# Scales for four row pairs at once, and GpSimd normalising eight pairs behind, in the finishing stage of a transformer block

### What does this kernel compute?

```python
x = x + conv(ln_c(x))           # over the 128 channels at each position
#   x = ln(act); left, right = (x @ W + b) * sigmoid(x @ Wg + bg)
#   out = einsum('bikc,bjkc->bijc', left, right)
#   out = (ln(out) @ Wo + bo) * sigmoid(x @ Wg + bg)
t = tokens(x)
t = t + ffn(ln_t(t))
#   logits = x @ gate_w.T + gate_b; softmax over all 147456 tokens
#   top 8 tokens of each of 64 experts; pooled, two layers, scattered back
```

### Which lines change?

The scales are made for four pairs together: 48 columns, in two halves, the variance and a first root by an integer shift and one correction at one step, a second correction at the next; the power is gone. The records go into slots of four pairs. The product is transposed seven pairs ahead instead of two, and loaded eight ahead; the input has its own load, four ahead. GpSimd normalises both halves of a pair in one instruction, eight pairs behind, into four buffers instead of two; ScalarE's half is gone. The steps after it move back accordingly. The two copies of the found candidates go from VectorE to GpSimd, and the exponentials are written in place.

```diff
+def first_root(pool, y, v, a):
+
+    def then():
+        pool.drain()
+
+    pool.tensor_scalar(y.bitcast(U32), v.bitcast(U32), -0.5, float(0x5F1FFFF9), ALU.mult, ALU.add)
+    then()
+    pool.tensor_tensor(a, y, y, ALU.mult)
+    then()
+    pool.tensor_tensor(a, a, v, ALU.mult)
+    then()
+    pool.tensor_scalar(a, a, -0.703952253, 0.703952253 * 2.38924456, ALU.mult, ALU.add)
+    then()
+    pool.tensor_tensor(y, y, a, ALU.mult)
+    then()
+
+
+def better_root(pool, y, v, a, b):
+
+    def then():
+        pool.drain()
+
+    pool.tensor_tensor(a, y, y, ALU.mult)
+    then()
+    pool.tensor_tensor(a, a, v, ALU.mult)
+    then()
+    pool.tensor_scalar(b, a, 0.375, -1.25, ALU.mult, ALU.add)
+    then()
+    pool.tensor_tensor(b, b, a, ALU.mult)
+    then()
+    pool.tensor_scalar(b, b, 1.0, 1.875, ALU.mult, ALU.add)
+    then()
+    return pool.tensor_tensor(y, y, b, ALU.mult)
...
-def half_scale(pool, st, s, minus_half, done):
...
+def half_variance(pool, st, s):
...
-    pool.tensor_tensor(s[:, 3], s[:, 1], minus_half[:], ALU.pow).then_inc(done, 1)
...
-    LOAD, TURN, WEIGH = 6, 2, 1
-    ADD, RECORD, NORM1, TURN1, LOGITS, SEARCH, PLACES, EXPS = 1, 2, 4, 5, 6, 7, 8, 8
+    LOAD, PRODUCT, LOAD_X, TURN, WEIGH = 8, 7, 4, 2, 1
+    ADD, RECORD, NORM1, TURN1, LOGITS, SEARCH, PLACES, EXPS = 1, 2, 8, 10, 11, 12, 13, 14
+    BATCH = 4
     XN, LOAD_XN = 4, 5
+    X1N = 4
...
-        st = sb("st3", [P, 2, 2, 2, T, 6])
-        small = sb("small3", [P, 4, 5, 4 * T])
-        minus_half = sb("minus_half3", [P, 4 * T])
-        x1n = sb("x1n", [P, 2, 2, T, C])
+        st = sb("st3", [P, 2, 2, BATCH, 2, T, 6])
+        small = sb("small3", [P, 2, 4, 2 * BATCH * 2 * T])
+        x1n = sb("x1n", [P, X1N, 2, T, C])
...
+        def slot(step):
+            return step.k // BATCH % 2
+
+        def columns(step, kind, h):
+
+            at = ((kind * BATCH + step.k % BATCH) * 2 + h) * T
+            return slice(at, at + T)
...
                 after(sp, y_done, pair.number(2 - 2 * U, 2))
+                sp.dma_start(prodT[k][:], prod_pairs[bass.ds(pair.number(), 1)].rearrange("n c h j -> c (n h) j")
+                             ).then_inc(prod_in[k], 16)
+
+            def load_x(pair):
+                k = pair.k
+
                 after(sp, x1_done, pair.number(2 - 2 * U, 2))
-                n = pair.number()
-                sp.dma_start(prodT[k][:], prod_pairs[bass.ds(n, 1)].rearrange("n c h j -> c (n h) j")
-                             ).then_inc(loaded[k], 16)
                 sp.dma_start(xin[:, k].rearrange("p h (t c) -> p (h t) c", t=T),
-                             x_pairs[bass.ds(n, 1)].rearrange("n p h t c -> p (n h t) c")).then_inc(loaded[k], 16)
+                             x_pairs[bass.ds(pair.number(), 1)].rearrange("n p h t c -> p (n h t) c")
+                             ).then_inc(x_in[k], 16)
...
             def residual(pair, h):
                 k = pair.k
                 pool.wait_ge(gated, pair.number(h + 1, 2))
                 if h == 0:
+                    pool.wait_ge(x_in[k], pair.group(U, 1) * 16)
                     after(pool, stored[k], pair.group(U) * 16)
+                    after(pool, x1n_done, pair.number(1 - U))
                 pool.tensor_tensor(x1[:, k, h, :], branch[:, k % 2, h, :], xin[:, k, h, :],
                                    ALU.add).then_inc(x1_done, 1)
 
-            def scales(pair):
-
-                if (pair + TURN).exists():
-                    pool.wait_ge(o_stats, pair.number(2 + 2 * TURN, 2))
-                if (pair - RECORD).exists():
-                    pool.wait_ge(x1_stats, pair.number(2 - 2 * RECORD, 2))
-                after(pool, x1n_done, (pair - NORM1).number())
-                half_scale(pool, st[:, pair.k % 2].rearrange("p a h t s -> p (a h t) s"), small[:, pair.k % 4],
-                           minus_half, scales_done)
+            def x1_normalise(pair):
+
+                seen = pair + RECORD
+                pool.wait_ge(scales_done, seen.group(BATCH, 3))
+                after(pool, x1T_done, pair.number(2 - 2 * X1N, 2))
+                at = slice(columns(seen, 1, 0).start, columns(seen, 1, 1).stop)
+                pool.tensor_tensor(x1n[:, pair.k % X1N].rearrange("p h t c -> p (h t) c"),
+                                   x1[:, pair.k].rearrange("p h (t c) -> p (h t) c", c=C),
+                                   small[:, slot(seen), 3, at].rearrange("p (n o) -> p n o", o=1)
+                                   .broadcast_to([P, 2 * T, C]), ALU.mult).then_inc(x1n_done, 1)
+
+            def variances(step):
+
+                last = step - 1
+                if (last + PRODUCT).exists():
+                    pool.wait_ge(o_stats, (last + PRODUCT).number(2, 2))
+                elif (last + (PRODUCT + 1 - BATCH)).exists():
+                    pool.wait_ge(o_stats, 2 * HALF)
+                if (last - RECORD).exists():
+                    pool.wait_ge(x1_stats, (last - RECORD).number(2, 2))
+                elif (last - (RECORD + BATCH - 1)).exists():
+                    pool.wait_ge(x1_stats, 2 * HALF)
+                s = small[:, slot(last)]
+                half_variance(pool, st[:, slot(last)].rearrange("p a u h t s -> p (a u h t) s"), s)
+                first_root(pool, s[:, 3], s[:, 1], s[:, 0])
+
+            def scales(step):
+
+                s = small[:, slot(step - 2)]
+                better_root(pool, s[:, 3], s[:, 1], s[:, 0], s[:, 2]).then_inc(scales_done, 1)
+                pool.drain()
+
+            def keep_found(pair):
+
+                g, place = pair.group(GROUP), pair.k // GROUP
+                pool.wait_ge(top_found, pair.group(GROUP, 1))
+                pool.tensor_copy(cand_v[:, bass.ds(g, 1), :].rearrange("p g k -> p (g k)"),
+                                 top_v[:, place, :]).then_inc(kept, 1)
+                pool.wait_ge(place_done, pair.group(GROUP, 1))
+                pool.tensor_copy(cand_i[:, bass.ds(g, 1), :].rearrange("p g k -> p (g k)"),
+                                 top_i[:, place, :]).then_inc(kept, 1)
 
             def step(pair):
                 if (pair - ADD).exists():
                     for h in range(2):
                         residual(pair - ADD, h)
                 if (pair - NORM1).exists():
-
-                    after(pool, x1T_done, (pair - NORM1).number(-2, 2))
-                    over_std(pool, pair - NORM1, 1).then_inc(x1n_pool, 1)
-                if (pair + TURN).exists() or (pair - RECORD).exists():
-                    scales(pair)
-
-            steps(pool, step, HALF, U, TURN, first=2)
+                    x1_normalise(pair - NORM1)
+                ended = pair - EXPS
+                if ended.exists() and ended.k % GROUP == GROUP - 1:
+                    keep_found(ended)
+                first = pair - pair.k % BATCH
+                if pair.k % BATCH < 2 and ((first - 1 + PRODUCT).exists() or (first - (RECORD + BATCH)).exists()):
+                    (variances, scales)[pair.k % BATCH](pair)
+
+            steps(pool, step, HALF, U, PRODUCT, first=2, more=8)
...
             def tokens1(pair, h):
-                pe.wait_ge((x1n_done, x1n_pool)[h], pair.number(1))
+                if h == 0:
+                    pe.wait_ge(x1n_done, pair.number(1))
                 after(pe, x1cp_done, pair.number(h, 2))
                 for t in range(T):
-                    last = pe.transpose(ps_t[:, t * P:(t + 1) * P], x1n[:, pair.k % 2, h, t, :], ident[:])
+                    last = pe.transpose(ps_t[:, t * P:(t + 1) * P], x1n[:, pair.k % X1N, h, t, :], ident[:])
                 last.then_inc(x1T_done, 1)
...
-                    for stage, at in ((gate, weigh), (tokens, turn), (product, turn), (tokens1, back)):
+                    for stage, at in ((gate, weigh), (tokens, turn), (product, pair + PRODUCT),
+                                      (tokens1, back)):
...
-            def x1_normalise(pair):
-                act.wait_ge(scales_done, pair.number(1 + RECORD + TURN))
-                after(act, x1T_done, pair.number(-3, 2))
-                s = small[:, (pair.k + RECORD) % 4]
-                for t in range(T):
-                    at = 2 * T + t
-                    last = act.activation(x1n[:, pair.k % 2, 0, t, :], x1[:, pair.k, 0, t * C:(t + 1) * C], ACT.Copy,
-                                          scale=s[:, 3, at:at + 1])
-                last.then_inc(x1n_done, 1)
...
             def bias(pair, h):
-                s = small[:, (pair.k - TURN) % 4]
+                seen = pair - PRODUCT
+                s = small[:, slot(seen), 3, columns(seen, 0, h)]
                 dve.wait_ge(y_done, pair.number(h + 1, 2))
                 if h == 0:
-                    dve.wait_ge(scales_done, pair.number(1))
+                    dve.wait_ge(scales_done, seen.group(BATCH, 3))
                 y = ps_y[h]
                 for t in range(T):
-                    at = h * T + t
```

(91 more changed lines are left out.)

### What does the profiler show before the change?

How to read it: one execution, slowest core, us unless ns; L and a number is a source line. 1 busy time by engine, 2 the same in 40 slices (tenths; PEclk the granted TensorE clock), 3 DMA queues, 4 the chain that set the end, 5 groups by cost and what they waited for, 6 DMA issues and landing times. The chain is left out here.

```text
span 3139.8 us, 76991 instructions
## 1 busy us (share of the span) xinstructions
PE 2777.1 (88%) x17591; PEld 2307.8 (74%) x17591; DVE 2568.4 (82%) x7522; ACT 2089.4 (67%) x4903; POOL 1896.0 (60%) x4090
## 2 busy tenths in 40 slices
PE   6999999999996699999997888888888888888835
PEld 4777777777775699999997777777777777777713
DVE  5999999999995577777776888888898888888952
ACT  5999999999995455555553666666666666666620
POOL 4777777777773000000004888888888888888860
PEclk8999999999998899999999999999999999999957
DMA  4999999999999999999987977777777777777636
GB/s 124 305 318 316 317 315 316 316 316 317 316 317 275 346 356 361 361 358 361 361 330 269 305 228 234 228 233 227 234 227 234 229 232 228 233 227 233 186 126 230
DMA packets 916815, 867.03 MB, mean 276 GB/s; under 512 B 26054, under 2 KB 814028, under 8 KB 904460
## 3 DMA queue, kind: packets, MB, share of 16 engines
q1 hardware_dynamic: 865036, 790.22, 78.8%
q10 hardware_dynamic: 51200, 75.51, 6.4%
q0 software_dynamic: 512, 0.53, 0.1%
HBM read 487.99 MB, written 377.75 MB: 276 GB/s over the span
## 5 line engine op out<-in xcount | busy, mean ns | idle before, releaser
L421 DVE SCALAR_TENSOR_TENSOR stage<-ps_w,mask_T,gates 128x256 f32 (+1 forms) x1152 | 501.9, 479 | 70.1 <-ACT gates L528 55.1
L489 PE MATMUL ps_w<-w_hi,xT_hi 128*128 128x512 f32 x1152 | 506.6, 440 | 0.4 <-DVE xT_lo L408 0.4
L630 DVE TENSOR_TENSOR lo<-raw,hi 128x1152 fp32r<-128x1152 f32 x256 | 336.3, 1355 | 203.7 <-ACT hi L598 118.9
L598 ACT ACTIVATE hi<-raw 128x1152 fp32r (+1 forms) x256 | 304.7, 1241 | 282.1 <-PE ps_p L666 232.0
L301 POOL TENSOR_TENSOR small<-small,minus_half 128x12 f32<-128x12 f32 x196 | 446.5, 2278 | 28.4 <-issue 0.9
L490 PE MATMUL ps_w<-w_lo,xT_hi 128*128 128x512 f32 x1152 | 455.5, 395 | 0.0
L491 PE MATMUL ps_w<-w_hi,xT_lo 128*128 128x512 f32 x1152 | 455.1, 395 | 0.0
L528 ACT ACTIVATE gates<-ps_w 128x256 f32<-128x256 f32 x1152 | 402.8, 381 | 75.5 <-PE ps_w L491 56.8
L662 PE MATMUL ps_p<-hi 128*128 128x384 f32 x1152 | 393.7, 342 | 62.0 <-DVE lo L630 57.7
L793 POOL MEMSET minus_half<- 128x12 f32 x1 | 0.1, 108 | 697.5 <-POOLq L548 697.5
L513 ACT ACTIVATE xn<-xin,small 128x128 f32<-128x128 f32 x960 | 409.0, 490 | 9.8 <-POOL small L456 9.8
(11 more groups left out here) (174 smaller groups left out, 6388.4 us busy)
## 6 DMA issues: line engine op xcount, KB each, us to landing
sides_scratch<-stage SPq DMA_DIRECT2D x144, 1024.0 KB, 7.1
raw<-sides_scratch SPq DMA_DIRECT2D x96, 1536.0 KB, 8.4
xin<-in_x_dram SPq DMA_DIRECT2D x192, 384.0 KB, 4.9
normal_scratch<-xn SPq DMA_DIRECT2D x192, 384.0 KB, 6.7
product_scratch<-prod ACTq DMA_DIRECT2D x128, 576.0 KB, 8.4
prodT<-product_scratch SPq DMA_DIRECT2D x192, 384.0 KB, 4.3
x<-in_x_dram SPq DMA_DIRECT2D x192, 384.0 KB, 4.8
xn<-normal_scratch SPq DMA_DIRECT2D x192, 384.0 KB, 3.8
```

The source lines that it names most:

```text
L421: dve.scalar_tensor_tensor(stage[:, bass.ds(buf, 1), t, :, :, ii // 2, :, ii % 2].rearrange("p b s g c -> p (b s g) c"), ps_w[tile][:, 0:2 ...
L489: pe.matmul(dst[:], hi[:, at], w_hi[:], start=True, stop=False)
```

### How long did it take before?

| | us |
|---|---|
| median of 3 runs (lowest, highest) | 3143.87 (3141.54, 3146.75) |
| profiled execution, its own time | 3141.93 |
| its span | 3139.8 |
| PE busy | 2777.1 (88%) |
| DVE busy | 2568.4 (82%) |
| ACT busy | 2089.4 (67%) |
| POOL busy | 1896.0 (60%) |

### What was expected?

GpSimd bounds the finishing stage at 6.84 us a pair; afterwards PE and DVE, near 5.9 us plus 0.3 us of waits, make 6.2. 3143.9 - 123 gained + 17 for added pipeline steps = 3038 us, range 3003 to 3080.

### Did it help?

Run time went down by 5.3%.

The changed kernel takes 2975.79 us (2971.27 to 2984.2, four runs) against 3145.19 us before: a ratio of 0.9466, interval 0.9443 to 0.9489. The kernel before was timed anew beside each group of runs: it took 3145.19 us here, 3146.21 beside four of the six experiments, and 3141.47 beside the old schedule with the root and the one with half of the rows on ScalarE.

What follows compares the result with a forecast made beforehand.

Steps and rivals of the forecast that it cites:

- GpSimd drop below the other two engines: Finishing stage: GpSimd, setting the pace at 6.84 us a pair, falls to 5.7 us and the floor passes to PE and DVE.
- 5.7 us a pair for GpSimd: Finishing stage, GpSimd afterwards: additions 1.96 us, normalisation 1.6, scales 1.6, two copies and the pause before the additions 0.5.
- The scales with the variance: GpSimd, finishing stage: 16 operations on 48 columns, 6.5 us for four pairs, so 1.6 us instead of 2.28 plus 1.06 plus drains.
- the normalisation: GpSimd, finishing stage: both halves normalised in one instruction, 1.6 us a pair, against 0.83 for one half before.
- 5.90 us of TensorE's: Finishing stage: PE's floor per pair, from its busy share before, 172.67/200 x 6.84 = 5.90 us.
- 5.90 us of VectorE's busy time a pair: Finishing stage: DVE's floor per pair, 6.14 us less 0.24 us for the copy, so 5.9 us.
- each would wait for the other: Finishing stage, PE and DVE: waits within a step and 1.8 us searches in two steps of four add 0.3 us a pair.
- The added steps: Pipeline of the finishing stage: five more steps at head, six at tail, partly filled, some 1.5 us each, cost 17 us.
- The feared loads: Way to no gain: product load, issued one step ahead of its transpose, lands late and holds PE 0.7 us a pair.
- small operations of nearer 0.6 us each with their drain: GpSimd, other half of the way to no gain: with late loads, the pair stays at 6.85 us and the kernel takes 3160 us.

### Why the kernel got faster than was forecast

The forecast was 3038 us, and the changed kernel took 2975.8.

**The main cause.** In the finishing stage GpSimd set the pace with its own work, 6.83 us a pair, and a third of that was one power of -0.5 on 12 columns (2.28 us). With the power replaced by a single small operation, and nothing else changed, the kernel took 2981.9 us instead of 3146.2, and GpSimd, which had waited for no other engine, then waited 151 us in 800 for VectorE. That kernel leaves the exact root out. The changed kernel replaces the power by eleven small operations on 48 columns for four pairs: 0.23 to 0.29 us each and 0.15 us of drain, 4.5 us in all, so 1.1 us a pair.

**Root and batch belong together.** The same eleven operations for one pair at a time made the kernel slower, 3431.9 us against 3141.5, since an operation on 12 columns takes 213 ns and one on 48 takes 287, with the same drain of 0.15 us. The batch with the power kept took 3045.3 us, which is 101 of the 169 us gained. The power itself gains little from a batch, because it costs 160 ns a column (2278 ns on 12 columns, 8036 on 48). The batch saved in the five operations of the variance instead, which with their stops went from 1.56 to 0.45 us a pair; the power gave 0.27 us, and the half of the normalisation that came from ScalarE took 0.65 us back.

That the forecast had GpSimd drop below the other two engines was right. It estimated 5.7 us a pair for GpSimd; its own work and pauses came to 5.1 (800 us less 84.0 and 17.5 us of waits for VectorE, over 138 pairs). The scales with the variance were put at 1.6 us and took 1.54, the normalisation at 1.6 and took 1.47.

The Trainium skill, GPSIMD Engine Reference, section 3.1 (Elementwise, side by side cycle accounting), gives about 2.6 cycles an element for an addition of two tensors and a fixed dispatch cost for each instruction. At the 1.2 GHz of its Specifications that is, as an estimate, 2.2 ns. This case agrees: from 213 ns on 12 columns and 1002 ns on 384 an operation on two tensors costs (1002 - 213)/372 = 2.1 ns a column, so that on 12 columns some 190 of the 213 ns are fixed.

**The pace afterwards: the step that failed.** The forecast took 5.90 us of TensorE's and 5.90 us of VectorE's busy time a pair, added 0.3 us because each would wait for the other, and came to 6.2 us. Measured were 5.80 us in the steady stretch (138 pairs in 800 us) and 5.84 over the stage, so 189 us were gained there and not 123. Both terms were too large. The busy time itself shrank: TensorE's from 5.90 to 195.64/200 x 5.80 = 5.67 us, VectorE's from 5.90 (without the copy) to 5.70. For TensorE the cause is the stop in each pair, 117 waits for the normalised rows in 117 pairs. The kernel before, TensorE's transposes in order of time, behind a stop and without one:

```profile
2200.98 0.49 PE L841 MATMUL ps_o<-ident,prodT 128*128 128x128 f32 x3
2202.39 0.54 PE L863 MATMUL ps_t<-ident,x1n 128*128 128x128 f32 x3 [0.93 <-POOL x1n L745]
...
2205.11 0.49 PE L841 MATMUL ps_o<-ident,prodT 128*128 128x128 f32 x3
2205.44 0.49 PE L863 MATMUL ps_t<-ident,x1n 128*128 128x128 f32 x3
```

Three transposes are recorded with 0.49 us, but the next three start 0.33 us after their start, so 0.16 us of the two records overlap. At a stop this overlap is gone, and the three behind it have 0.54 us: 0.21 us more of busy time for the same work, of the 0.23 by which it shrank. On VectorE 0.04 us is the conversion of the found places, which left VectorE too and which the forecast did not take off, and 0.09 us is in the groups' means, which fell by 4 to 5 ns (350 to 346, 278 to 274, 282 to 277, 547 to 542). The remaining 0.07 us was not traced. And the waiting on each other came to 0.1 us, not 0.3: VectorE stood idle 1.6 per cent of the time, although the two searches of 1.75 us fall in two steps of four.

**The added steps.** Six more steps at the end and five at the head were priced at 17 us. The end, from the last addition to the next phase, cost 17.1 us. The head cost 1.8: from TensorE's first transpose to the first addition the changed kernel takes 21.1 us against 15.8, but the first transpose comes 7.3 us after the product phase and not 10.8, since it waits for a load of the product and no longer for one of the normalised input. With the old distances, the power left out and the copies moved, the kernel took 2947.1 us at nearly the same pace (5.82), so the long pipeline is a cost and not a gain; the root needs it only as far as it needs the batch.

**The feared loads.** The load of the product, issued one step ahead of its transpose, was named as a way to lose, together with small operations of nearer 0.6 us each with their drain. In the steady stretch TensorE has no wait for the load, and the small operations of the root took 0.39 to 0.44 us with their stop. The wait came true only in the kernel with the power on 48 columns, 46.5 us in 29 waits. A likely reason: the load stands in SyncE's queue behind the store of the step before, and in that kernel SyncE waited at the store 259.3 us in 800 for GpSimd's additions, up to 7.1 us at once, against 14.4 us and 2.8 in the changed kernel. No run moved the load ahead of the store, so this is not shown.

**Parts that brought little or nothing.** Taking ScalarE's half of the normalisation off it: with it back, 2971.5 us against 2975.8, no difference. The two copies: with them back on VectorE 2999.9 us, so they are worth 24 us, and not the 46 us (0.24 us a pair, 192 pairs) that the profile before suggested for one of them. In the old schedule with the power left out they were worth 35 us (2981.9 to 2947.1). The exponentials written in place were not tried by themselves.

### What carries over to other kernels?

When an engine that no one suspects is nearly full and is waited for, look for the one instruction on it whose cost grows by the element, and ask whether cheaper ones cover it once several steps are batched; test both halves, since here the batch alone gave 101 of the 169 us, and the cheap operations alone cost 290 us. Take the floor of the next engine from busy time with caution: an engine that stops in each step has a busy time that shrinks when it runs through (5.90 to 5.67 us here). A deeper pipeline is worth only what it makes possible, and its steps are paid, here mostly at the end of the stage (17.1 us).

### What did the hardware show beside this?

The copy of eight columns on VectorE took 952 to 969 ns in each of 29 executions before, and 187 ns in the new schedule (172 in the old one without the power) once it fell elsewhere. In the trace before it starts at 2226.70 us, 0.06 us after an addition of GpSimd, and ends at 2227.67, when the first of the two additions of 1.0 us is over; the four others in 2000 to 2100 us begin as close behind an addition. Without the power the copy starts beside an operation of 0.20 us. So, by these times, the copy waited for GpSimd's instruction. The conversion of the same size took 172 ns, but it started 0.93 us into the additions, when the first was nearly over. The Trainium skill, SBUF — State Buffer, section "SBUF: two separate sides", says that VectorE in a two-port mode and GpSimd share one pair of ports by an exclusive lock, and that the one that comes second blocks for the whole instruction. The 961 ns agree with that, and so does the fall to 172 ns with no change of the copy itself; no run here shows in which mode the copy ran.

GpSimd's power costs 160 ns a column of 128 partitions beside 2.1 ns for an addition. ScalarE loads its tables 16 times at 1.28 us in 800 us of the changed kernel, where the kernel before has one load in its whole finishing stage; TensorE waits 4.0 us in all for it. All four kernels of the new schedule have these loads and none of the old, and which part of the change brings them is open.
